# Macaron block: head pairs turned two at a time, and a fourth PSUM bank for the row logits

**Profile.** How to read it: one execution, slowest core, us unless ns; L and a number is a source line. 1 busy time by engine, 2 the same in 40 slices (tenths; PEclk the granted TensorE clock), 3 DMA queues, 4 the chain that set the end, 5 groups by cost and what they waited for, 6 DMA issues and landing times.

```text
span 218.1 us, 3385 instructions; the slowest of 8 cores (215.3 to 218.1 us)
## 1 busy us (share of the span) xinstructions
PE 210.2 (96%) x1098; PEld 152.3 (70%) x1101; DVE 151.7 (70%) x410; ACT 141.7 (65%) x267; POOL 101.3 (46%) x129
## 2 busy tenths in 40 slices
PE   5999999999999999999999999999999999999994
PEld 1477788888888867457655445767787788888873
DVE  2748676667667888998889953649565776667681
ACT  2469686676766563787777694357767676766651
POOL 4227669776665725070243443200436864764420
PEclk9999999999999999999999999999999999999999
DMA  4984069973400000000000000450039820000001
GB/s 102 281 240 138 16 123 290 320 224 122 144 0 0 0 0 3 2 2 4 1 1 1 4 3 3 117 172 3 0 25 294 296 64 3 0 0 0 0 3 48
DMA packets 16353, 16.62 MB, mean 76 GB/s; under 512 B 1872, under 2 KB 10704, under 8 KB 16336
## 3 DMA queue, kind: packets, MB, share of 16 engines
q1 hardware_dynamic: 16048, 16.40, 26.0%
q10 hardware_dynamic: 288, 0.01, 0.1%
HBM read 16.07 MB, written 0.29 MB: 75 GB/s over the span
## 4 chain that ended last, share of the span: by engine, by line
PE 83%; DVE 8%; ACT 3%; DMA 2%; POOL 2%; issue 1%; SPq 0%; DVEq 0%; ACTq 0%; POOLq 0%
PE psum L1133 19%; PE psum L1134 18%; PE psum L1135 18%; PE psum L1333 6%; PE psum L1256 4%; PE psum L1303 4%; PE psum L1374 3%; PE psum L1356 3%; DMA x_sb<-in_L_attn_x 2%; DVE qt L862 2%; PE psum L1406 1%; DVE psum L858 1%; DVE shared L894 1%; ACT shared L623 1%; PE psum L1386 1%
## 5 line engine op out<-in xcount | busy, mean ns | idle before, releaser
L858 DVE TENSOR_TENSOR psum<-psum,shared 128x512 f32<-128x512 f32 x62 | 43.1, 698 | 32.9 <-ACT shared L623 32.9
L623 ACT ACTIVATE shared<-psum 128x512 f32<-128x512 f32 x62 | 37.0, 600 | 35.5 <-PE psum L1135 35.4
L1133 PE MATMUL psum<-xt_hi,w_hi 128*128 128x512 f32 x126 | 50.0, 397 | 0.0
L1135 PE MATMUL psum<-xt_hi,w_lo 128*128 128x512 f32 x126 | 50.0, 396 | 0.0
L1134 PE MATMUL psum<-xt_lo,w_hi 128*128 128x512 f32 x126 | 49.9, 396 | 0.0
L479 POOL TENSOR_TENSOR w_lo<-w_raw,w_hi 128x512 fp32r<-128x512 f32 x22 | 28.5, 1297 | 30.9 <-ACT w_hi L666 30.8
L862 DVE TENSOR_TENSOR qt<-psum,qt 128x512 fp32r<-128x512 f32 x62 | 42.3, 681 | 0.2 <-ACT qt L630 0.2
L630 ACT CAST qt<-psum 128x512 fp32r<-128x512 f32 x62 | 36.2, 584 | 1.1 <-DVE psum L858 1.1
L485 POOL TENSOR_TENSOR shared<-shared 128x512 f32<-128x512 f32 x14 | 18.2, 1297 | 24.6 <-DVE shared L894 24.5
L1133 PEld LDWEIGHTS psum<-xt_hi,w_hi 128*128 128x128 f32 x126 | 23.7, 188 | 6.1 <-issue 0.2
L479 POOL TENSOR_TENSOR w_lo<-kcat,w_hi 128x512 fp32r<-128x512 f32 x18 | 23.5, 1305 | 9.4 <-ACT w_hi L666 9.4
(11 more groups left out here) (178 smaller groups left out, 293.3 us busy)
## 6 DMA issues: line engine op xcount, KB each, us to landing
shared<-cw_dram SPq DMA_DIRECT2D x16, 256.0 KB, 7.4
w_raw<-in_L_ffn_w_gate SPq DMA_DIRECT2D x8, 256.0 KB, 3.8
w_raw<-in_L_ffn_w_up SPq DMA_DIRECT2D x8, 256.0 KB, 4.3
w_raw<-in_L_ffn_w_down SPq DMA_DIRECT2D x8, 256.0 KB, 5.3
kcat<-in_L_ffn_w_gate SPq DMA_DIRECT2D x6, 256.0 KB, 5.5
kcat<-in_L_ffn_w_up SPq DMA_DIRECT2D x6, 256.0 KB, 5.5
kcat<-in_L_ffn_w_down SPq DMA_DIRECT2D x6, 256.0 KB, 6.6
x_sb<-in_L_attn_x SPq DMA_DIRECT2D x2, 128.0 KB, 3.4
```

The lines of the kernel that those rows point to most:

```text
L623: nc.scalar.activation(s_buf[:, f % 2, :], gate(n, f), ACT.Silu).then_inc(silu_done, 1)
L858: nc.vector.tensor_tensor(up(n, f), up(n, f), s_buf[:, f % 2, :], ALU.mult).then_inc(h_done, 1)
L1133: nc.tensor.matmul(o, a_hi, b_hi, start=start, stop=False)
L1135: return nc.tensor.matmul(o, a_lo, b_hi, start=False, stop=stop)
```

**Old kernel.**

| what | before |
|---|---|
| median time of 3 runs | 219.8 us (219.7 to 220.18) |
| the profiled execution's own time | 219.9 us |
| its span, slowest core | 218.1 us (cores 215.3 to 218.1) |
| PE busy | 210.2 us (96%) |
| DVE busy | 151.7 us (70%) |
| ACT busy | 141.7 us (65%) |
| POOL busy | 101.3 us (46%) |
| attention: first turn of a pair to the last projection | about 91 to 139 us of the span |

**Task.**

```python
# x: (8, 512, 128) f32
x = x + 0.5 * ffn(layernorm(x))            # 8 experts, soft routing
x = x + attn(layernorm(x))
x = x + 0.5 * ffn(layernorm(x))

def attn(x):                               # T = 512, 16 heads of 8
    q, k, v = heads(x @ Wqkv + bqkv)
    std = einsum('bhid,bhjd->bhij', q, k) * 8 ** -0.5
    lines = plucker(x @ W1p, x @ W2p)      # 6 numbers a head and token
    bias = einsum('bhic,bhjc->bhij', lines, lines @ J6.T)
    logits = where(causal, -inf, std + bias * plucker_scale)
    return softmax(logits) @ v @ Wout + bout
```

**Patch.** Pair 1 is still turned in the first step. The other six are turned two at a time: 2 and 3 behind fill 0 of the second step, 4 and 5 behind its fill 3, and 6 and 7 behind fill 0 of the third step. From the third pair on the turns go through banks 2, 3, 0, 1 in turn, and bank 7 is no longer used for them. The row logits have banks 4 to 7 for the first 24 fills (four steps) and banks 4 to 6 afterwards; the first values wait until those 24 have been read. The first logits proper wait for all 16 turned banks to be copied, where they waited for 12. The clock-keeping matmuls of the first step write bank 4, behind the reading of the first fill.

```diff
-        junk = [*(xn[:, BANK // 2 * i:BANK // 2 * (i + 1)].bitcast(BF16) for i in range(2)), sb("junk", [P, BANK], BF16)[:]]
+        junk = [*(xn[:, BANK // 2 * i:BANK // 2 * (i + 1)].bitcast(BF16) for i in range(2)), *(sb(f"junk{i}", [P, BANK], BF16)[:] for i in range(2))]
...
-        TURNED_AT = {(0, 1): 1, (1, 0): 2, (1, 2): 3, (1, 4): 4, (2, 0): 5}
-        TURNED_SINGLY = {(2, 1): (0, 6), (2, 3): (1, 6), (3, 1): (0, 7), (3, 3): (1, 7)}
-        EARLY = 6
-        T_BANKS = (2, 3, 2, 3, 2, 3, 0, 1, 2, 3, 0, 1)
+        TURNED_AT = {(0, 1): (1,), (1, 0): (2, 3), (1, 3): (4, 5), (2, 0): (6, 7)}
+        T_BANKS = (2, 3, 2, 3, *((2, 3, 0, 1) * (NP // 2 - 1)))
...
-            if u < 2 * EARLY:
-                bank = T_BANKS[u]
-                return psum[:, bank, :], max([w for w in range(u) if T_BANKS[w] == bank], default=-1)
-            return PV, u - 1 if u > 2 * EARLY else -1
+            bank = T_BANKS[u]
+            return psum[:, bank, :], max([w for w in range(u) if T_BANKS[w] == bank], default=-1)
+
+        WIDE = 24
+
+        def m_bank(n):
+
+            return n % 4 if n < WIDE else n % 3
+
+        def fill_bank(n):
+            return psum[:, 4 + m_bank(n), :]
+
+        def bank_freed(n):
+
+            return max([w + 1 for w in range(n) if m_bank(w) == m_bank(n)], default=0)
...
-            if (s, i) in TURNED_AT:
-                return [(k, TURNED_AT[s, i]) for k in range(2)]
-            return [TURNED_SINGLY[s, i]] if (s, i) in TURNED_SINGLY else []
+            return [(k, a) for a in TURNED_AT.get((s, i), ()) for k in range(2)]
...
-                if fills >= 3:
-                    pe.wait_ge(m_free, fills - 2)
+                if bank_freed(fills):
+                    pe.wait_ge(m_free, bank_freed(fills))
                 fills += 1
-                return M[(fills - 1) % 3]
+                return fill_bank(fills - 1)
...
-                    pe.wait_ge(t_free, 2 * EARLY)
+                    pe.wait_ge(t_free, 2 * NP)
...
-                    if g == 0:
-                        pe.wait_ge(t_free, 2 * NP)
+                    if g > 0:
+                        pe.wait_ge(pv_free, g)
                     else:
-                        pe.wait_ge(pv_free, g)
+                        pe.wait_ge(m_free, WIDE)
...
                     if (s, i) == (0, 3):
-                        keep_clock(4, 7)
+                        pe.wait_ge(m_free, 1)
+                        keep_clock(4, 4)
```

More of the change, by code:

```diff
@@ L254, in macaron_block @@
         S = [psum[:, 0:2, :], psum[:, 2:4, :]]
-        M = [psum[:, 4 + b, :] for b in range(3)]
         PV = psum[:, 7, :]
@@ L1072, in row_maxima @@
                         for t in ts:
-                            last = row_max(a, hh, t, m, junk[(fills - 1) % 3])
+                            last = row_max(a, hh, t, m, junk[m_bank(fills - 1)])
                         if part == 1 and hh == 0 and a:
@@ L1294, in turn_pair @@
                     pe.wait_ge(t_free, freed_by + 1)
-                elif turns < 2 * EARLY and T_BANKS[turns] < 2:
+                elif T_BANKS[turns] < 2:
                     pe.wait_ge(v_done, T_BANKS[turns] + 1)
```

**Effect.** New time over old: 1.0123, so slower.

The changed kernel took 222.93 us (median of 4, 221.99 to 244.35) against 219.75 us before. The ratio is 1.0123, with a 95% interval of 1.007 to 1.0176: slower by about 2.7 us. The execution of 244.35 us, in which a whole die ran at a lower clock, is left out of the ratio but not of the median.

What follows compares the result with a forecast made beforehand. TensorE was taken as held back early by unread banks, later itself the bound. A 0.7 us gain, partly given back, plus smaller savings put first values 0.3 to 0.7 us earlier; taking 0.5, 219.8 - 0.5 = 219.3 us, range 218.5 to 220.2.

Steps and rivals of the forecast that it cites:

- Nothing is removed, so only waits can be won: Whole loop: the same transposes, fills and copies run, only turn order and bank count change, so only waits can shrink.
- TensorE is the bound later and carries a lead or a loss to the end: From the first values on: TensorE is full and carries the lead, taken as 0.5 us, to the end.
- The turn of pair three was to begin 0.7 us earlier: Behind fill 6: four banks wait for fill 2's reading, not fill 3's; start near 96.5 instead of 97.18 us.
- VectorE was to leave the third step 0.2 to 0.5 us late: Second and third steps: paired turns keep VectorE without a new fill for over 2 us; third step left 0.2-0.5 us later.
- The fourth step was to run without a gap: Fourth step: it loses its turns, about 1.0 us of TensorE, so VectorE runs there without a gap.
- my strongest way to a slower kernel: Second and third steps: VectorE starved by about 1 us, not recovered in the fourth; 220.3 us; slower by over 0.2%: 0.20.
- The larger groups of turns were to save about 0.2 us each: Turns of head pairs: fewer, larger groups save a handover of about 0.2 us each.
- The first values were to begin 0.3 to 0.7 us sooner: Start of the first values: all terms together bring it 0.3 to 0.7 us before 113.09 us.
- four banks let TensorE run ahead: Fourth step: with four row-logit banks TensorE can run ahead; no size of its own given.

**Why the prediction was wrong.**

The forecast was 219.3 us, faster by 0.5 us, within 218.5 to 220.2; measured were 222.93 us and a ratio of 1.0123.

The main cause is TensorE's clock. A step of the loop is six fills of row logits. The change moves the four single turns of the third and fourth steps, about 2 us of TensorE work, ahead to the start of the third step, and leaves the rest of both steps without turns. There, 18.6 to 20.8 us after the first turn, seven of the eight profiled cores were granted 0.50 (1.2 GHz) in place of 1.00 (2.4 GHz) for 3.4 or 6.8 us. On those cores the attention ended 49.38 to 50.46 us after its first turn. On the one core that kept its clock it ended at 48.11 us, 0.33 us sooner than before (48.44). With ten 128x256 matmuls of zeros put into the emptied stretch no core fell, all ended at 48.9 us, and the ratio to the kernel before was 1.0019 instead of 1.0123. With the turns alone moved and only three banks, seven cores fell again and the kernel took 221.56 us against 219.25; with the fourth bank alone, for the first twelve fills, none fell and it took 218.93 us. That the fall costs the time is measured. That the emptied stretch brings it on rests on these runs, and is not measured more finely than they part it.

The Trainium skill, "TensorE: Matmul & The Clock Gate", section "What's actually happening", says that a gate passes half or all of the clock pulses by how busy TensorE has been lately; the trace agrees: 0.50 and 1.00 are the only levels in the profiled executions. The same section says that this judging is not tied to the kernel's start. The profile fits that: eight cores with the same instructions, alike within 0.03 us up to the start of the fifth step, fell at different moments and one not at all. The page's section "A second HAM failure mode: psum-queue depth-cycling" describes a kernel that stands shortly and often between groups of matmuls as it goes round its PSUM banks, so that its clock goes to and fro. Here too there was no long wait: in the last 4 us before one of the falls the weight loads stood three times for VectorE, 0.43 us at most and 0.81 us in all. In the same stretch before the change they stood once, for 0.47 us, with 27 matmuls instead of 23.

Step by step:

- "Nothing is removed, so only waits can be won" left out that the work in a stretch also bears on the clock that the stretch is granted. The granted clock was 1.00 in every row that I had read, and I carried it over to an order of work that those rows don't show. This is the step that failed. The kernel itself gave the hint: it spends matmuls of zeros elsewhere to keep the clock up.
- That TensorE is the bound later and carries a lead or a loss to the end held. The 1.27 us that the least disturbed of the fallen cores had lost (49.38 against 48.11) stood already at the start of the sixth step (25.07 against 23.78), and nothing of it came back.
- The turn of pair three was to begin 0.7 us earlier, with the fourth bank. It began 0.48 us earlier on the slowest core (5.65 instead of 6.13 us behind the first turn). The release was as said, but from the end of the read (98.48 us of the span) to the start of the turn (99.03) 0.55 us passed, where I had put 0.35.
- VectorE was to leave the third step 0.2 to 0.5 us late; it left it 0.39 us late (16.49 against 16.10). The fourth step was to run without a gap, and did: 3.48 us instead of 4.18. VectorE's starving was also my strongest way to a slower kernel, at 220.3 us; it isn't what made it slower. With the turns alone moved, VectorE came to the third step 1.4 us late (12.69 against 11.26), and the one core that kept its clock still ended the projection only 0.14 us late.
- The larger groups of turns were to save about 0.2 us each, a term for which I gave no row. The chain of the changed kernel has two pairs in 1.90 us, against twice the 1.02 us of a pair before: 0.14 us saved for each pair that joined another.
- The first values were to begin 0.3 to 0.7 us sooner. They began 0.32 us sooner on the core that kept its clock (21.64 instead of 21.96 us behind the first turn), and 0.03 to 0.05 us sooner on the others.
- That four banks let TensorE run ahead held only in part. In every step but the first the third fill carries the turn of the last pair's maxima, which waits for all reads of the step before, whatever the number of banks; that wait was 0.43 us in the fourth step and again in the fifth.
- At full clock the two halves add up: the fourth bank alone gave about 0.48 us, the new order of the turns alone cost 0.14 us, and together they gave 0.33 us where 0.5 us was forecast.

Of the 2.7 us that the ratio makes, the profile gives 0.9 to 2.0 us to the fall, net of the gain (49.38 to 50.46 against 48.44). In two other executions of the changed kernel, of 222.16 and 221.99 us, the slowest cores' spans were 220.3 and 220.2 us. In 27 later executions of the kernel before, the slowest core's span was 216.9 to 218.8 us, at the median 217.5, or 2.7 us less. Where the rest of the difference arose in them no trace shows. When a core comes to its first turn also varies, by 2.4 us before and 5.0 us after, in code that the change leaves alone.

Left open: whether the small matmuls held the clock by the work that they add or by the delay that they bring with it, and how many of them, and where, would be enough. The four banks of the third and fourth steps weren't tried without the new order of the turns.

**What to carry to other kernels.**

Before moving TensorE work out of a stretch, look at what stays there: a stretch in which it ends up waiting for VectorE, in several short waits, may be granted half the clock, and then what comes behind it pays (1.3 to 2.4 us here for about 2 us of work moved). Read the granted clock by core and by window in every profile, since a core that escapes gives the price of the change without the fall. And try the halves of a change apart: here the bank was the gain and the order of the turns the harm.

**What the runs showed of the hardware.**

- The granted clock can fall without any long wait: in the last 4 us before it fell, TensorE of one core was busy 3.81 us by the profile, with single waits of at most 0.43 us at the weight loads. Before the change it was busy 3.73 us of the same stretch, with one wait of 0.47 us, and kept its clock. The modelled busy share doesn't tell the two apart. The sum of these waits does: 0.81 against 0.47 us, and 0.54 us with the ten small matmuls put in, where no core fell.
- While VectorE sets the pace a fall costs nothing: on three cores it began 0.8 to 1.4 us before the fifth step, and they came to that step with the others. The loss came in the fifth and sixth steps.
- At 0.50 a group of eight value matmuls took 1.86 us instead of 0.99 us, and the fifth step 5.1 to 5.3 us instead of 3.8.
- Small additions held the clock on all eight cores, but weren't free. Ten 128x256 matmuls of zeros, each of which held back the next fill by 0.21 us, cost 0.80 us; ten of 128x512, at 0.32 us each, cost 1.85 us.
- The chain of waits named a DMA into `qt` (1.63 us) just ahead of a row-logit fill that has no wait on any DMA. The weight load of the same fill names VectorE's read, with a wait of 0.47 us, and the code waits for just that, the read of the fill three before; the DMA's landing fell together with it (both at about 110.6 us, core 5). A releaser in the chain is a guess by time, and is to be held against the code.
